# Second attention: score products in four pieces, with output products between them

## The chip, the cores and the metric

One Trainium2 chip, eight cores. Each core runs the same program on its eighth of the batch (16 of 128 sequences of 64 tokens) and the cores exchange nothing. The metric is the device time of the slowest core in microseconds; every time below is in microseconds unless marked otherwise.

## The reference

Two layers, each a gated cross attention and a gated mixture of experts, on x of 128 x 64 x 128 with a context of the same shape:

```
x = x + tanh(g_xattn[0]) * attention0(layernorm(x), ctx, ctx)    # 16 heads of 8
x = x + tanh(g_ffn[0])   * experts0(layernorm(x))                # 32 experts of 64, top 8, and a shared one
x = x + tanh(g_xattn[1]) * attention1(layernorm(x), ctx, mask)   # 16 heads of 64, with a key mask
x = x + tanh(g_ffn[1])   * experts1(layernorm(x))                # 8 experts of 512, top 2
```

The change is in the third line:

```
q = x @ Wq.T;  k, v = split(context @ Wkv.T)
sim = einsum(q, k) * 64**-0.5;  sim = where(mask, sim, -max)
attn = softmax(sim);  out = einsum(attn, v)
return out @ Wout.T + b_out
```

## The kernel before

A core holds 1024 tokens as 8 tiles of 128. The second attention (`attention_1`) works on pairs of tiles, so four pairs, i = 0 to 3. Query and key weights are multiplied together ahead of time (M), value and output weights too (N), so that for each pair there are these steps:

- z, the normalized x of a pair, is transposed by TensorE (`fa.turn_z`, L327), and split into a high part by ScalarE (`high_part`, L334) and a low part by VectorE (`low_part`, L338).
- G = M z for 16 heads: `make_g` makes two heads with six products (L345 to L347), `keep_g` on ScalarE stores them (L352). The G of pair i+1 is made while pair i is attended to.
- The scores: `score(i, t)` for tile t of the pair. It has two halves, each with one product that adds the mask (L1371) and eight products with G as weights and 64 context columns in full f32, which the trace lists as 16 rows (L1377). So a pair has four such quarters.
- The softmax of one tile: VectorE takes maximum and difference (`softmax_shift`, L1214, L1216), ScalarE the exponential (L1327), VectorE the sum and its reciprocal (`denominators`, L1221, L1223), GpSimd the division in two halves (`normalize`, L1166).
- `turn_probs(i, t)`: TensorE transposes the probabilities in two halves of four (L1385); ScalarE and VectorE split them (`turned_high` L1303, `turned_low` L1227).
- U = context times probabilities, eight times three products for a pair (`make_u`, L1360 to L1362), split by ScalarE and VectorE (`u_high` L1296, `u_low` L1232).
- The output product of pair i-1, `output`: 16 heads by three products (L1393 to L1395), 48 in all, into one bank. Then bias (`output_turned`, L1307), transposing back (`turn_y`, L1401) and `update` of x (L1204).

Each engine runs its own queue in program order, and semaphores tie the queues together. The order in which G and U alternate on TensorE and ScalarE is written out by hand (`FIRST`, `MIDDLE`, `LAST`, with a bank for each step; pairs 1 and 2 use `MIDDLE`); "position" below counts in these lists. In pairs 1 and 2 VectorE's order is: z of pair i+1, shift of tile 0, low part of z, shift of tile 1, denominators of tile 0, denominators of tile 1, then the low parts. In pairs 0 and 3 the denominators of tile 0 come ahead of the shift of tile 1. TensorE's order in pairs 1 and 2 is: score(i,0), transposed z of pair i+1, score(i,1), all 48 output products of pair i-1, turn_probs(i,0), two G, turn_y, turn_probs(i,1), then G and U in turn. In pair 3 it is: score, transposed z for the experts, score, 24 output products, turn_probs(3,0), 24 output products, the router's logits, turn_y, turn_probs(3,1), eight U. In pair 0 four G come ahead of all scores. GpSimd also splits the next stage's expert weights between its divisions (L1177, L1179).

Of the kernel before, what the change touches and what calls it, by code (L numbers as in the profile page):

```python
# [25 lines left out]
P = 128  # L26
B, S, D = 128 // CORES, 64, 128
# [1070 lines left out]
def attention_1(nc, s, a):  # L1098
# [7 lines left out]
    with ExitStack() as ctx:  # L1106
# [18 lines left out]
        for_experts = work[:, 1, :]  # L1125
# [67 lines left out]
        def _(dve):  # L1193
# [49 lines left out]
            for i in range(N):  # L1243
# [3 lines left out]
                if last:  # L1247
                    f1.normalize(dve, 0)
                softmax_shift(i, 0)
                if 0 < i < N - 1:  # L1250
                    fa.low_part(dve, i + 1, turned)
# [12 lines left out]
                if i > 0:  # L1264
                    turned_low(i, 0)
                    if last:
                        f1.compare_logits(dve, 0, for_experts)
                    turned_low(i, 1)
                if 0 < i < N - 1:
                    update(i - 1)  # L1270
# [21 lines left out]
        def _(act):  # L1292
# [12 lines left out]
            def output_turned(k):  # L1305
                act.wait_ge(out_mm, 2 * k + 2)
# [11 lines left out]
            for i in range(N):  # L1318
                last = i == N - 1
                context_high(i)  # L1320
                if 0 < i < N - 1:
                    fa.high_part(act, i + 1, turned)
# [17 lines left out]
                for position, (kind, bank) in enumerate(order(i)):  # L1340
                    c = made_before(i, position, kind)
                    if i > 0 and position == (0 if last else 2):
# [14 lines left out]
        def _(pe):  # L1357
# [6 lines left out]
            def score(i, t):  # L1364
                if i > 0:
                    pe.wait_ge(pT_ready, 4 * i - 1 + t)
                if t == 0:
                    if i > 0:
                        pe.wait_ge(u_ready, 8 * i - 8 + read_before(i - 1, 3, len(order(i - 1)), "U"))
                for half in range(2):  # L1370
                    pe.matmul(scores[:, t, 4 * half:4 * half + 4, :, :].rearrange("p r b j -> p r (b j)"), s.ones[:, :],  # L1371
                              s.mask_add[:, 2 * i + t, :].unsqueeze(1).broadcast_to([1, 4, P]), start=True, stop=False,
                              skip_group_check=True)
                    for r in range(4 * half, 4 * half + 4):
                        for b in range(2):
                            at = (2 * i + t) * P + b * S
                            last = pe.matmul(scores[:, t, r, b, :], fa.g[:, r, 2 * t + b, :, :].rearrange("p h i -> p (h i)"),  # L1377
                                             s.ctxT[:, at:at + S], start=False, stop=True, skip_group_check=True)
                last.then_inc(scores_mm, 1)
# [9 lines left out]
            def output(k, half):  # L1389
                pe.wait_ge(u_ready, 8 * k + 4 * half + 4)  # L1390
                n_hi, n_lo = s.mn_hi[:, HEADS * D:], s.mn_lo[:, HEADS * D:]
                for h in range(8 * half, 8 * half + 8):
# [3 lines left out]
                last.then_inc(out_mm, 1)  # L1396
# [416 lines left out]
```

## Time and profile before

| | |
|---|---|
| median of 3 runs | 453.25 us (450.73 to 454.85) |
| span of the profiled execution, slowest core (3) | 450.7 us |
| spans of all cores | 435.3 to 450.7 us |
| TensorE products busy on core 3 | 394.1 us, 87% |
| VectorE, ScalarE, GpSimd busy | 309.6, 232.2, 192.2 us |

The profile is of one execution. Its own time is not listed apart from its span of 450.7, which lies at the fastest run shown (450.73). In the profile a row of the timeline has the start in us from the span's start, the duration, the engine (PE is TensorE, DVE VectorE, ACT ScalarE, POOL GpSimd), the line of the kernel, the operation, what it writes and reads, and in brackets the idle time of its engine before it with what ended it. A row of sums by stretch has the stretch, its length, the busy time of PE, PEld (weight loads), DVE, ACT and POOL with the number of instructions, the mean granted TensorE clock (1.00 is 2.4 GHz, 0.50 is 1.2 GHz), and the share and rate of the DMA. Ends of TensorE products are modelled and reach into the next product, so intervals between products are read from their starts.

### The profile page before, as it was taken

How to read it: one execution, taken by the hardware profiler on the slowest of the kernel's cores; microseconds unless marked ns; L12 is line 12 of the kernel's file. 1: busy time of each engine (PE TensorE's matmuls, PEld its weight loads, DVE VectorE, ACT ScalarE, POOL GpSimd, SP SyncE). 2: the span in 40 equal slices, each digit the busy share in tenths (PEclk: the TensorE clock that was granted, in tenths of full speed). 3: DMA queues.
4: the chain of work that ended last, by engine and by line, in shares of the span. 5: the costliest groups of instructions: out<-in, count | busy, mean ns of one | idle time of the engine just before them, and what ended most of it. 6: DMA issues, size and time to landing. Idle time of an engine off the chain costs nothing. (4 is left out here: it accounts for less than half of the span.)

```text
span 450.7 us, 6189 instructions; the slowest of 8 cores (435.3 to 450.7 us)
## 1 busy us (share of the span) xinstructions
PE 394.1 (87%) x2144; PEld 310.3 (69%) x2144; DVE 309.6 (69%) x599; ACT 232.2 (52%) x398; POOL 192.2 (43%) x149
## 2 busy tenths in 40 slices
PE   2556887759999999998999999899889897999996
PEld 1445666536766667787789889779776674767774
DVE  2519578978587585565647737765868998767874
ACT  2453886614745445525712812722446565667662
POOL 2025253704545543311715504601805564666673
PEclk9969899669999999995858957976999899899999
DMA  6950111000000000020110210110000000000000
GB/s 169 198 178 16 45 60 60 1 1 0 2 1 1 1 0 2 0 95 0 48 47 1 55 41 0 47 48 1 0 2 0 0 2 1 0 1 23 1 1 23
DMA packets 5145, 13.21 MB, mean 29 GB/s; under 512 B 1641, under 2 KB 2306, under 8 KB 4858
## 3 DMA queue, kind: packets, MB, share of 16 engines
q1 hardware_dynamic: 3530, 8.56, 7.1%
q0 software_dynamic: 1152, 4.19, 3.0%
q8 instruction: 17, 0.28, 0.3%
q10 hardware_dynamic: 432, 0.07, 0.1%
q14 instruction: 14, 0.11, 0.1%
HBM read 12.29 MB, written 0.52 MB: 28 GB/s over the span
## 5 line engine op out<-in xcount | busy, mean ns | idle before, releaser
L1517 POOL TENSOR_TENSOR e_hidden_lo<-e_hidden,e_hidden_hi 128x512 fp32r<-128x512 f32 x48 | 65.3, 1368 | 53.6 <-ACT e_hidden_hi L1602 52.7
L949 POOL TENSOR_TENSOR e_hidden_lo<-e_hidden,e_hidden_hi 128x512 fp32r<-128x512 f32 x32 | 41.9, 1309 | 56.3 <-ACT e_hidden_hi L962 56.0
L1613 ACT ACTIVATE e_active<-e_up,b_sb 128x512 f32<-128x512 f32 x64 | 43.5, 685 | 19.6 <-PE e_up L1570 19.5
L1646 DVE TENSOR_TENSOR e_hidden<-e_spread,e_active 128x512 f32<-128x512 f32 x64 | 42.5, 688 | 14.9 <-ACT e_active L1613 11.3
L1166 POOL TENSOR_TENSOR a_probs<-a_probs,a_rden 128x512 f32<-128x512 f32 x16 | 17.2, 1098 | 72.4 <-DVE a_rden L1223 72.4
L1377 PEld LDWEIGHTS a_scores<-ctxT_sb,fa_g 128*128 128x128 f32 x256 | 44.1, 268 | 4.9 <-issue 4.9
L1377 PE MATMUL a_scores<-ctxT_sb,fa_g 128*128 128x64 f32 x256 | 46.8, 359 | 0.0
L1029 DVE TENSOR_TENSOR e_raised<-e_up,e_gated 128x512 f32<-128x512 f32 (+1 forms) x34 | 23.4, 688 | 24.8 <-PE e_up L876 18.1
L1602 ACT ACTIVATE e_hidden_hi<-e_hidden 128x512 fp32r<-128x512 f32 x48 | 29.9, 625 | 15.9 <-DVE e_hidden L1646 15.9
L972 ACT ACTIVATE e_gated<-e_gate 128x512 f32<-128x512 f32 (+1 forms) x34 | 20.1, 593 | 25.1 <-PE e_gate L876 25.1
L962 ACT ACTIVATE e_hidden_hi<-e_hidden 128x512 fp32r<-128x512 f32 x34 | 21.3, 628 | 21.4 <-DVE e_hidden L1011 21.2
L1327 ACT ACTIVATE a_probs<-a_probs 128x1024 f32<-128x1024 f32 x8 | 8.5, 1057 | 41.4 <-DVE a_probs L1216 41.4
L1568 PE MATMUL e_up<-zT_hi,w_hi 128*128 128x512 f32 x64 | 27.8, 435 | 1.1 <-PEq L1106 1.1
L456 POOL TENSOR_TENSOR a_probs<-a_probs,a_rden 128x1024 f32<-128x1024 f32 x8 | 15.2, 1902 | 29.9 <-DVE a_rden L512 29.9
L1214 DVE TENSOR_REDUCE a_top<-a_scores 128x16 f32<-128x1024 f32 x8 | 9.8, 1225 | 25.3 <-PE a_scores L1377 25.3
L1570 PE MATMUL e_up<-zT_hi,w_lo 128*128 128x512 f32 x64 | 25.8, 403 | 0.0
L1569 PE MATMUL e_up<-zT_lo,w_hi 128*128 128x512 f32 x64 | 25.7, 401 | 0.0
L726 PE MATMUL a_scores<-a_kz,a_qm 128*128 128x256 f32 x64 | 19.1, 451 | 3.2 <-ACT a_qm L604 3.2
L1011 DVE TENSOR_TENSOR e_hidden<-e_spread,e_raised 128x512 f32<-128x512 f32 x32 | 21.7, 678 | 0.0
L1393 PE MATMUL late<-a_u_hi,mn_hi 128*128 128x256 f32 x64 | 20.3, 317 | 0.0
L1649 DVE CAST e_hidden_hi<-e_hidden 128x512 fp32r<-128x512 f32 x16 | 19.0, 1190 | 1.5
L874 PE MATMUL e_up<-zT_hi,w_hi 128*128 128x512 f32 (+1 forms) x34 | 19.8, 583 | 0.0
(294 smaller groups left out, 1120.0 us busy)
## 6 DMA issues: line engine op xcount, KB each, us to landing
a_staging<-in_w_moe POOLq DMA_DIRECT2D x8, 512.0 KB, 3.9
a_staging<-in_w_moe SPq DMA_DIRECT2D x5, 640.0 KB, 4.6
fa_g<-in_wq SPq DMA_DIRECT2D x1, 512.0 KB, 10.1
fa_g<-in_wk SPq DMA_DIRECT2D x1, 512.0 KB, 11.0
fa_g<-in_wv SPq DMA_DIRECT2D x1, 512.0 KB, 12.6
fa_g<-in_wo SPq DMA_DIRECT2D x1, 512.0 KB, 16.4
ctx_sb<-in_ctx SPq DMA_DIRECT2D x1, 512.0 KB, 11.9
out<-x_sb SPq DMA_DIRECT2D x2, 256.0 KB, 2.0
```

Of the source, the lines that this page charges most:

```text
L949: pool.tensor_tensor(hidden_lo[:, g % RING, :], hidden[:, g % RING, :], hidden_hi[:, g % RING, :].bitcast(F32), ALU.subtract).then_inc(hid ...
L962: act.activation(hidden_hi[:, g % RING, :], hidden[:, g % RING, :], ACT.Copy, bias=0.0).then_inc(hidden_hi_ready, 1)
L1011: dve.tensor_tensor(hidden[:, g % RING, :], spread[:, j % 2, :], raised[:, g % 2, :], ALU.mult).then_inc(hidden_ready, 1)
L1029: dve.tensor_tensor(raised[0:m, g % 2, :], up[0:m, g % 2, :], gated[0:m, g % 2, :], ALU.mult).then_inc(raised_ready, 1)
L1377: last = pe.matmul(scores[:, t, r, b, :], fa.g[:, r, 2 * t + b, :, :].rearrange("p h i -> p (h i)"), s.ctxT[:, at:at + S], start=False, st ...
L1517: pool.tensor_tensor(hidden_lo[:, q % RING, :], hidden[:, r, :], hidden_hi[:, q % RING, :].bitcast(F32), ALU.subtract).then_inc(lo_by_pool, 1)
L1568: pe.matmul(up[:, q % 4, :], w_hi, z_hi, start=True, stop=False)
L1569: pe.matmul(up[:, q % 4, :], w_hi, z_lo, start=False, stop=False)
L1570: pe.matmul(up[:, q % 4, :], w_lo, z_hi, start=False, stop=True).then_inc(up_mm, 1)
L1602: act.activation(hidden_hi[:, q % RING, :], hidden[:, q % 4, :], ACT.Copy, bias=0.0).then_inc(hi_ready, 1)
L1613: act.activation(active[:, q % 4, :], up[:, q % 4, :], ACT.Gelu, bias=s.b1[:, q:q + 1]).then_inc(active_ready, 1)
L1646: dve.tensor_tensor(hidden[:, r, :], spread[:, e % 2, :], active[:, r, :], ALU.mult).then_inc(hidden_ready, 1)
```

## The change

`score` takes a half as an argument and does one quarter; `output` takes a range of heads. In pairs 1 and 2 TensorE now first waits for and transposes z of pair i+1 (into another bank, `next_z`), and then goes: quarter, heads 0 to 3, quarter, heads 4 to 7, quarter, heads 8 to 10, quarter, heads 11 to 15, turn_probs(i,0). Pair 3 is like that, with the experts' z transposed behind head 7, heads 11 to 13, turn_probs(3,0), heads 14 and 15, logits. In pair 0 one G stands ahead of each quarter. The second turn_probs and its high part move from position 2 to 4, VectorE's low part of z moves ahead of the shift of tile 0, and `update` of the pair before goes between the two low parts of the probabilities.

```diff
--- before.py
+++ after.py
@@ -1122,7 +1122,7 @@
         scores = ps("scores", [P, 2, 8, 2, S])
         work = ps("work", [P, 3, 512])
         late = s.late
-        for_experts = work[:, 1, :]
+        for_experts, next_z = work[:, 1, :], work[:, 2, 0:2 * P]
         out_sum, turned = late[:, 0:2 * P], late[:, 2 * P:4 * P]
 
         c_hi_ready, c_ready = sem("c_hi_ready"), sem("c_ready")
@@ -1246,9 +1246,9 @@
                     fa.normalize(dve, i + 1)
                 if last:
                     f1.normalize(dve, 0)
+                if 0 < i < N - 1:
+                    fa.low_part(dve, i + 1, next_z)
                 softmax_shift(i, 0)
-                if 0 < i < N - 1:
-                    fa.low_part(dve, i + 1, turned)
                 if i == 0 or last:
                     denominators(i, 0)
                 softmax_shift(i, 1)
@@ -1265,9 +1265,9 @@
                     turned_low(i, 0)
                     if last:
                         f1.compare_logits(dve, 0, for_experts)
+                    if not last:
+                        update(i - 1)
                     turned_low(i, 1)
-                if 0 < i < N - 1:
-                    update(i - 1)
                 for n in range(8):
                     u_low(i, n)
                     if last and n == 3:
@@ -1303,7 +1303,7 @@
                 act.activation(pT_hi[:, slot(m)], turned_from(m), ACT.Copy, bias=0.0).then_inc(pT_hi_ready, 1)
 
             def output_turned(k):
-                act.wait_ge(out_mm, 2 * k + 2)
+                act.wait_ge(out_mm, k + 1)
                 act.activation(yT[:, 0:2 * P], out_sum, ACT.Identity, bias=s.b_out[:, 0:1]).then_inc(yT_ready, 1)
 
             def context_high(k):
@@ -1319,7 +1319,7 @@
                 last = i == N - 1
                 context_high(i)
                 if 0 < i < N - 1:
-                    fa.high_part(act, i + 1, turned)
+                    fa.high_part(act, i + 1, next_z)
                 for t in range(2):
                     if i == 0 and t == 1:
                         turned_high(i, 0)
@@ -1339,7 +1339,7 @@
                     turned_high(i, 0)
                 for position, (kind, bank) in enumerate(order(i)):
                     c = made_before(i, position, kind)
-                    if i > 0 and position == (0 if last else 2):
+                    if i > 0 and position == (0 if last else 4):
                         turned_high(i, 1)
                     if kind == "U":
                         u_high(i, c)
@@ -1361,22 +1361,21 @@
                 pe.matmul(bank_of(bank), s.c_hi[:, t, b, :], pT_lo[:, c], start=False, stop=False)
                 pe.matmul(bank_of(bank), s.c_lo[:, t, b, :], pT_hi[:, c], start=False, stop=True).then_inc(u_mm, 1)
 
-            def score(i, t):
-                if i > 0:
+            def score(i, t, half):
+                if i > 0 and half == 0:
                     pe.wait_ge(pT_ready, 4 * i - 1 + t)
-                if t == 0:
-                    if i > 0:
+                    if t == 0:
                         pe.wait_ge(u_ready, 8 * i - 8 + read_before(i - 1, 3, len(order(i - 1)), "U"))
-                for half in range(2):
-                    pe.matmul(scores[:, t, 4 * half:4 * half + 4, :, :].rearrange("p r b j -> p r (b j)"), s.ones[:, :],
-                              s.mask_add[:, 2 * i + t, :].unsqueeze(1).broadcast_to([1, 4, P]), start=True, stop=False,
-                              skip_group_check=True)
-                    for r in range(4 * half, 4 * half + 4):
-                        for b in range(2):
-                            at = (2 * i + t) * P + b * S
-                            last = pe.matmul(scores[:, t, r, b, :], fa.g[:, r, 2 * t + b, :, :].rearrange("p h i -> p (h i)"),
-                                             s.ctxT[:, at:at + S], start=False, stop=True, skip_group_check=True)
-                last.then_inc(scores_mm, 1)
+                pe.matmul(scores[:, t, 4 * half:4 * half + 4, :, :].rearrange("p r b j -> p r (b j)"), s.ones[:, :],
+                          s.mask_add[:, 2 * i + t, :].unsqueeze(1).broadcast_to([1, 4, P]), start=True, stop=False,
+                          skip_group_check=True)
+                for r in range(4 * half, 4 * half + 4):
+                    for b in range(2):
+                        at = (2 * i + t) * P + b * S
+                        last = pe.matmul(scores[:, t, r, b, :], fa.g[:, r, 2 * t + b, :, :].rearrange("p h i -> p (h i)"),
+                                         s.ctxT[:, at:at + S], start=False, stop=True, skip_group_check=True)
+                if half == 1:
+                    last.then_inc(scores_mm, 1)
 
             def turn_probs(i, t):
                 for half in range(2):
@@ -1386,14 +1385,16 @@
                                             s.ident[:, :])
                     last.then_inc(pT_mm, 1)
 
-            def output(k, half):
-                pe.wait_ge(u_ready, 8 * k + 4 * half + 4)
+            def output(k, first, end):
+
+                pe.wait_ge(u_ready, 8 * k + (4 if end <= 8 else 8))
                 n_hi, n_lo = s.mn_hi[:, HEADS * D:], s.mn_lo[:, HEADS * D:]
-                for h in range(8 * half, 8 * half + 8):
+                for h in range(first, end):
                     pe.matmul(out_sum, n_hi[:, h * D:(h + 1) * D], u_hi[:, h, :], start=(h == 0), stop=False)
                     pe.matmul(out_sum, n_hi[:, h * D:(h + 1) * D], u_lo[:, h, :], start=False, stop=False)
                     last = pe.matmul(out_sum, n_lo[:, h * D:(h + 1) * D], u_hi[:, h, :], start=False, stop=(h == 15))
-                last.then_inc(out_mm, 1)
+                if end == HEADS:
+                    last.then_inc(out_mm, 1)
 
             def turn_y(k):
                 pe.wait_ge(yT_ready, k + 1)
@@ -1409,37 +1410,44 @@
 
             for i in range(N):
                 last = i == N - 1
+                pe.wait_ge(fa.g_ready, 8 * i + 8)
                 if i == 0:
                     pe.wait_ge(fa.zT_ready, 2)
-                    for c in range(EARLY):
-                        if c == 1:
-                            turn_experts()
-                        if order(0)[c][1] == 4:
-                            pe.wait_ge(experts_added, 1)
-                        fa.make_g(pe, c, bank_of(order(0)[c][1]))
-                pe.wait_ge(fa.g_ready, 8 * i + 8)
-                score(i, 0)
-                if 0 < i < N - 1:
+                    fa.make_g(pe, 0, bank_of(order(0)[0][1]))
+                    turn_experts()
+                    score(0, 0, 0)
+                    fa.make_g(pe, 1, bank_of(order(0)[1][1]))
+                    score(0, 0, 1)
+                    fa.make_g(pe, 2, bank_of(order(0)[2][1]))
+                    score(0, 1, 0)
+                    pe.wait_ge(experts_added, 1)
+                    fa.make_g(pe, 3, bank_of(order(0)[3][1]))
+                    score(0, 1, 1)
+                else:
+                    if not last:
+                        pe.wait_ge(u_ready, 8 * i - 8 + read_before(i - 1, 2, len(order(i - 1)), "U"))
+                        fa.turn_z(pe, i + 1, next_z)
+                    score(i, 0, 0)
                     if i > 1:
                         pe.wait_ge(x_new, i - 1)
                     else:
                         pe.wait_ge(u_ready, 7)
-                    fa.turn_z(pe, i + 1, turned)
-                if last:
-                    f1.turn_z(pe, 0, for_experts)
-                score(i, 1)
-                if 0 < i < N - 1:
-                    pe.wait_ge(fa.zT_ready, i + 2)
-                if i > 0:
-                    output(i - 1, 0)
-                if last:
-                    turn_probs(i, 0)
-                if i > 0:
-                    output(i - 1, 1)
-                if last:
-                    f1.logits(pe, 0, for_experts)
-                if 0 < i < N - 1:
-                    turn_probs(i, 0)
+                    output(i - 1, 0, 4)
+                    score(i, 0, 1)
+                    output(i - 1, 4, 8)
+                    if last:
+                        f1.turn_z(pe, 0, for_experts)
+                    score(i, 1, 0)
+                    output(i - 1, 8, 11)
+                    score(i, 1, 1)
+                    output(i - 1, 11, 14 if last else 16)
+                    if last:
+                        turn_probs(i, 0)
+                        output(i - 1, 14, 16)
+                        f1.logits(pe, 0, for_experts)
+                    else:
+                        turn_probs(i, 0)
+                        pe.wait_ge(fa.zT_ready, i + 2)
                 for position, (kind, bank) in enumerate(order(i)):
                     c = made_before(i, position, kind)
                     g_read, u_read = read_before(i, bank, position, "G"), read_before(i, bank, position, "U")
@@ -1449,6 +1457,7 @@
                         turn_probs(i, 1)
                     if i > 0 and position == (0 if last else 2):
                         turn_y(i - 1)
+                    if i > 0 and position == (0 if last else 4):
                         turn_probs(i, 1)
                     if g_read and position >= (0 if i else EARLY):
                         pe.wait_ge(fa.g_ready, 8 * i + 8 + g_read)
@@ -1463,10 +1472,10 @@
                         make_u(c, bank)
                         if last and c == 7:
                             pe.wait_ge(x_new, N - 1)
-                            output(i, 0)
+                            output(i, 0, 8)
                     elif i > 0 or position >= EARLY:
                         fa.make_g(pe, c, bank_of(bank))
-            output(N - 1, 1)
+            output(N - 1, 8, 16)
 
 
 def experts_1(nc, s, a):
```

## Rows read from the trace of the kernel before

**Rows 1.** Page, part 2: the clock TensorE was granted, in tenths, by slice.

```profile
PEclk9969899669999999995858957976999899899999
```

**Rows 2.** List of cores: span and mean granted clock.

```profile
core 3: 450.7 us, clock 0.900
core 4: 435.3 us, clock 0.936
```

**Rows 3.** Sums by stretch, core 3, one row a pair.

```profile
192.59:223.64 31.05, 29.10 (x161) 25.09 (x161) 19.26 (x43) 14.89 (x25) 10.39 (x10) 0.78 0.16 51
223.64:258.26 34.62, 34.49 (x209) 31.28 (x209) 21.34 (x30) 15.07 (x28) 15.33 (x12) 0.80 0.10 32
258.26:295.61 37.35, 35.05 (x209) 31.23 (x209) 22.98 (x42) 15.27 (x27) 12.41 (x10) 0.82 0.14 43
295.61:333.54 37.93, 36.17 (x218) 32.40 (x218) 26.89 (x50) 12.11 (x22) 11.46 (x8) 0.82 0.00 1
```

**Rows 4.** Sums by stretch, core 4: one row for each pair.

```profile
188.46:216.84 28.38, 25.26 (x160) 21.52 (x160) 19.17 (x43) 14.88 (x25) 10.40 (x10) 0.94 0.13 41
216.84:245.46 28.62, 28.47 (x209) 25.67 (x209) 19.81 (x30) 15.07 (x28) 15.00 (x12) 1.00 0.17 54
245.46:276.18 30.72, 28.81 (x208) 25.61 (x209) 22.39 (x42) 15.25 (x27) 12.75 (x11) 1.00 0.14 40
276.18:317.06 40.88, 39.23 (x218) 35.24 (x218) 26.75 (x50) 12.06 (x22) 11.22 (x8) 0.75 0.03 10
```

**Rows 5.** Sums, core 4: score blocks of pairs 1 and 3; first output products.

```profile
216.84:226.05 9.21, 9.21 (x72) 8.00 (x72) 4.72 (x8) 2.77 (x6) 2.91 (x2) 1.00 0.32 106
276.18:292.91 16.73, 16.73 (x73) 14.61 (x74) 7.05 (x15) 2.95 (x6) 2.04 (x2) 0.52 0.06 22
292.74:297.40 4.66, 4.66 (x24) 4.66 (x24) 3.71 (x4) 1.06 (x1) 0.00 (x0) 0.50 0.02 4
```

**Rows 6.** Timeline, core 3, TensorE: output products of pair 1.

```profile
238.08 0.41 PE L1395 MATMUL late<-a_u_hi,mn_lo 128*128 128x256 f32 x1
...
240.64 0.36 PE L1395 MATMUL late<-a_u_hi,mn_lo 128*128 128x256 f32 x1
...
242.52 0.28 PE L1395 MATMUL late<-a_u_hi,mn_lo 128*128 128x256 f32 x1
...
243.96 0.28 PE L1395 MATMUL late<-a_u_hi,mn_lo 128*128 128x256 f32 x1
```

**Rows 7.** Timeline, core 4: behind the score block of pair 1.

```profile
226.22 1.23 DVE L1214 TENSOR_REDUCE a_top<-a_scores 128x16 f32<-128x1024 f32 x1 [1.86 <-PE a_scores L1377]
...
230.29 3.23 POOL L1166 TENSOR_TENSOR a_probs<-a_probs,a_rden 128x512 f32<-128x512 f32 x3 [8.18 <-DVE a_rden L1223]
```

**Rows 8.** Timeline, core 4: end of pair 0.

```profile
216.51 0.40 PE L1362 MATMUL a_work<-a_pT_hi,c_lo 128*128 128x512 f32 x1
...
218.18 0.59 DVE L114 TENSOR_SCALAR fa_z<-x_sb,ln_mean,ln_rstd 128x128 f32<-128x128 f32 x2
```

**Rows 9.** Timeline, core 3, VectorE: the same z.

```profile
224.98 2.13 DVE L114 TENSOR_SCALAR fa_z<-x_sb,ln_mean,ln_rstd 128x128 f32<-128x128 f32 x2
```

**Rows 10.** Timeline, core 3: pair 3 from its last score on.

```profile
310.48 1.23 DVE L1214 TENSOR_REDUCE a_top<-a_scores 128x16 f32<-128x1024 f32 x1 [3.94 <-PE a_scores L1377]
...
318.86 0.19 DVE L279 COPY f_logit<-a_work 128x32 f32<-128x32 f32 x1 [1.00 <-PE a_work L162]
...
322.91 0.50 PE L1360 MATMUL a_scores<-a_pT_hi,c_hi 128*128 128x512 f32 x1 [1.57 <-DVE a_pT_lo L1227]
```

**Rows 11.** Timeline, core 4, TensorE: waits ahead of pair 3.

```profile
274.82 0.47 PE L1360 MATMUL a_work<-a_pT_hi,c_hi 128*128 128x512 f32 x1 [1.47 <-issue]
...
276.18 0.37 PE L1371 MATMUL a_scores<-mask_add,ones 1*128 1x512 bf16 x1 [0.42 <-DVE a_u_lo L1232]
```

**Rows 12.** Sums: first score quarter of pair 3, core 4, then 0.

```profile
276.18:278.42 2.24, 2.24 (x12) 2.00 (x13) 1.87 (x7) 0.93 (x3) 0.00 (x0) 0.68 0.42 166
...
287.99:290.23 2.24, 2.24 (x18) 1.93 (x18) 1.87 (x7) 0.92 (x3) 0.00 (x0) 1.00 0.40 165
```

## The prediction

> **What bounds the kernel now.** The page comes first: TensorE is busy for 87% of the span, so the time is TensorE's own work plus its few waits, and that work is slower where the line PEclk dips, which it does most in slices 19 to 28 of 11.3 us [rows 1]. The list of cores comes next, since the time is that of the slowest: core 3 has 450.7 us at a mean granted clock of 0.900, core 4 has 435.3 us at 0.936 [rows 2]. The changed code runs in the second attention, so I cut that stage by pair on both cores. Core 3 needs 31.05, 34.62, 37.35 and 37.93 us, together 140.95, with granted clocks of 0.78 to 0.82 [rows 3]; core 4 needs 28.38, 28.62, 30.72 and 40.88, together 128.60, and it has pairs 1 and 2 at a clock of 1.00 [rows 4]. These two cores run the same program on like data, so they are a comparison that the trace hands over: 28.62 against 34.62 is what a fall of the clock costs one pair. Outside the stage they differ by only 3 us (309.75 and 306.70), so the slowest core is the slowest because of this stage.
>
> Where does the clock fall? In the score products: core 4's score block of pair 1 takes 9.21 us at 1.00, that of pair 3 takes 16.73 us at 0.52, a difference of 7.5 us [rows 5]. The products behind it start at the low level (1.2 GHz): on core 3 twelve output products (four heads) take 240.64-238.08 = 2.56 us, and 243.96-242.52 = 1.44 us once the clock is back, so one costs 0.213 or 0.120 us [rows 6]. That is what the edit goes for. What matters is what else it moves.
>
> **Part 1: 33 output products go ahead of the end of the scores (pairs 1 and 2).** Of 48 products (16 heads by 3) only 15, heads 11 to 15, stay behind the last score piece. After that piece VectorE runs maximum and shift of the second tile and only then, in an order that the diff leaves alone, the denominators of the first; on core 4 its maximum starts at 226.22, GpSimd's normalizing at 230.29, and 1.08 us later (3.23/3) the first half can be transposed, so at about 231.4 [rows 7]. Today TensorE has 48 x 0.12 = 5.8 us of output products there, from 226.05 up to 231.8, and so waits for next to nothing. Afterwards it has 15 x 0.12 = 1.8 us, to 227.85, and idles 3.5 us. The G products begin no earlier (the second half of the division is GpSimd's, 1.08 us behind the first, either way). The 33 products are paid ahead and nothing comes back: 33 x 0.12 = +4.0 us a pair.
>
> **Part 2: the next pair's transposed z in front of the first score.** TensorE's queue is in order, and the new first instruction of a pair waits for the normalized z, which VectorE makes after the last u_low. On core 4 the last product of pair 0 starts at 216.51, so it ends at about 216.75, and z's two operations run from 218.18 to 218.77, behind the last u_low: the wait is 2.0 us [rows 8]; all the pair's scores, output pieces and so its whole softmax are queued behind it. Today the scores start at 216.84. On core 3 the two operations took 2.13 us beside GpSimd's w_lo instead of 0.59 [rows 9], which would make it 3.5 as the other end; I take 2.0, the row without that overlap. ScalarE's high part and VectorE's low part follow within 1 us and are done before the first softmax step needs VectorE, so they cost nothing; the cover is the two score quarters and eight heads in between.
>
> **Part 3: the rest of the moves.** turn_probs(i,1) with its high part goes from position 2 to 4 behind one G and one U. Its result is wanted by the third U, with two G and one U between; its own path of eight transposes and two splits is about as long as those: 0, at most +1 a pair. update(i-1) slips between the two splits: a small step of VectorE in slack, 0. f1.turn_z of the last pair moves back behind eight heads, its z is early: 0. No DMA moves.
>
> **Part 4: pair 0.** G products and scores alternate, the same work; the first tile's maximum comes earlier. Core 3 spent 31.05 us here, core 4 28.38 with less of the low level [rows 3, 4]. If the clock holds, core 4's time less up to 1.5 us (its transposes came late after slow G products) is to be had: -4.1 on core 3, between 0 and -4.2.
>
> **Part 5: the last pair.** Here the denominators are early, so heads 11 to 15 and the transposes follow without a wait, but the third U hangs on VectorE: on core 3 it waited 1.57 us for a_pT_lo, at the end of a chain of c_lo, pT_lo, the router's logits (for which VectorE idled 1.00) and their comparing [rows 10]. The earlier logits can give back that 1.0 us. From the last score, just ahead of VectorE's maximum at 310.48, to that U at 322.91 it is 12.6 us now, 11.6 then; behind it 10.63 us to the stage's end at 333.54, unchanged. With a full clock: 9.2 + 4.0 + 11.6 + 10.6 = 35.4 against 37.93, -2.5.
>
> **Sum at a full clock**, slowest core: pair 0 -4.1; pair 1 28.62+4.0+2.0 = 34.6 against 34.62, 0; pair 2 30.72+6.0 = 36.7 against 37.35, -0.7; pair 3 -2.5. Together -7.3 us: a span of 443.4. So even then only core 3's lost clock is bought back, and a core like 4 gets slower by 12 us in pairs 1 and 2.
>
> **Does the clock stay full?** The pieces as such should help: products at 0.12 us each interrupt every score piece. But both new waits are idle time, and the trace shows what idle time ahead of scores does. Before pair 3 core 4 idles 1.47 us and then 0.42 us, 1.9 us within 2.9 [rows 11]. The first quarter of the scores behind that (2.24 us) has a mean granted clock of 0.68 on core 4, and it is below 1.00 on five of the eight cores; the other three have 1.00, core 0 for one [rows 12]. The new wait of 2.0 us in front of the scores of pairs 1 and 2, followed by just such a quarter, should do the same: about 5 in 8 for each core and pair, and the old wait stands ahead of pair 3. Once low, the clock comes back late: core 3's uninterrupted output products were still slow up to that at 240.64 [rows 6], and core 4's had 0.50 over their first 4.66 us [rows 5]. A piece of four heads is 2.56 us at that level with a slow score piece behind it; so I expect a block that starts low to remain low most times, about 5 in 10 for each block in all. Its price: 7.5 for the scores and 33 x (0.213-0.120) = 3.1 for the products, 10.6 us; 0 at the other end. The 3.5 us of idle time in part 1 is longer than any wait of this stage; I expect the clock low behind it in each of pairs 1 and 2, in dense products at half speed for about 5 us, 2.4 us each (0 to 3.4), and 1.0 (0 to 3) for the like waits late in pair 3.
>
> The Trainium skill's page "TensorE: Matmul & The Clock Gate" (Part 1) says that throttled is the default state and activity releases it, which speaks for the pieces; its section on HAM oscillation says that bursts of products with waits between them start throttled again each time, which speaks against the waits. The first alone would give the fast rival below, the second in every block the slowest. The trace agrees with both: core 4 stayed at 1.00 through pair 1 and fell behind the waits of pair 3.
>
> **How the numbers follow.** The time is that of the slowest of eight cores. With about one half for each of three blocks, nearly every run has a core with two low blocks, and many one with three. Likeliest two: -7.3 + 2 x 10.6 + 2 x 2.4 + 1.0 = +19.7, a span of 470.4. The profiled execution has a span of 450.7, and the fastest run shown is 450.73; the median, 453.25, stands 2.5 above. I carry the 2.5 over: **472.9 us**. What this measurement can tell from no change is about 1%, 4.5 us.
>
> **Rivals.** (a) Three low blocks, the change doing nothing for the clock: +10.6, 483.5; chance 0.2. Core 3 was low in all four pairs already. (b) One low block: 462.3; 0.14. (c) No low block but the waits' own cost (4.8 and 1.0): 451.8, the same as before; 0.14. (d) Faster: the clock stays full through both waits and all pieces on every core, 443.4 + 2.5 = 445.9; 0.12. Its place is the first score piece behind the z wait: if that has a granted clock of 1.00 on the slowest cores of pairs 1 and 2, and the G products behind the 3.5 us wait too, this wins; each block that falls takes 10.6 back, and one is enough to lose it. For it speaks that three of eight cores kept 1.00 through a quarter after 1.9 us; against it, that it needs all of them. The forecast has 0.4. Range: (c) to (a) with the bounds of the small terms, 451 to 486; it leaves out (d). Faster by over 1% 0.12, within 1% 0.14, slower 0.74.
>
> **What would show it.** TensorE idle about 2.0 us before each of pairs 1 and 2, released by fa_z; idle about 3.5 us before turn_probs(1,0) and (2,0), released by GpSimd; the time from the last score to the first G unchanged at a full clock; granted clock below 0.6 in two score blocks of the slowest core; pair 0 about 27 us; core 4's like (fast before) no longer 13 us ahead in this stage. I am wrong if score blocks with pieces between them keep 1.00 after the z wait, or if a low block recovers inside its first piece.

## The result, and the profile after it

The changed kernel takes 466.60 us (median of 4, 464.87 to 470.59) against 453.53 us before: a ratio of 1.028, 95% interval 1.020 to 1.036. It is slower by 2.8%. The forecast was 472.9 us, with a range of 451 to 486. The profiled execution took 468.16 us. Some executions, of every kernel, have the cores of one die at a lower clock: the ratios here leave those out and the medians do not, and the profiled executions of experiments 2, 4 and 5 are of that kind, so their rows are read only for what happens in and around a block.

The clock by slice, the row that answers to [rows 1]:

```profile
PEclk9967989779999999999655955799889999999999
```

The list of cores, for [rows 2]:

```profile
core 2: 466.3 us, clock 0.898
core 3: 459.0 us, clock 0.918
core 4: 460.4 us, clock 0.915
core 5: 449.9 us, clock 0.937
```

Core 2 is now the slowest. More telling is the rest: seven of the eight cores have 458.0 us or more, where core 4 had 435.3 before. The low clock is no longer one core's bad luck. Slices 10 to 19 now hold nines, pair 0 among them, and the low digits of this stage are in slices 20 to 22 and 24 to 26 (of 11.7 us), the score blocks of pairs 1 and 2.

Sums by stretch on core 2, one row a pair, from the first G product (for [rows 3]), and then its score blocks of pairs 1, 2 and 3, from the first mask product to the last score (for [rows 5]); the columns are those of the groups before:

```profile
193.52:220.12 26.60, 23.80 (x160) 19.91 (x160) 19.06 (x43) 14.61 (x25) 10.41 (x10) 1.00 0.14 43
220.12:265.87 45.75, 41.78 (x209) 37.41 (x208) 19.70 (x29) 14.76 (x27) 15.29 (x12) 0.66 0.12 37
265.87:314.20 48.33, 41.72 (x209) 36.84 (x208) 22.98 (x41) 14.90 (x27) 12.39 (x10) 0.72 0.09 31
314.20:350.75 36.55, 33.55 (x219) 29.10 (x218) 26.12 (x52) 12.22 (x22) 11.31 (x8) 0.91 0.00 1
...
222.65:244.52 21.87, 21.87 (x103) 19.66 (x103) 2.87 (x3) 1.44 (x2) 2.48 (x2) 0.55 0.08 25
268.40:291.49 23.09, 23.09 (x103) 20.88 (x103) 2.88 (x3) 1.44 (x2) 0.00 (x0) 0.52 0.00 1
314.80:328.31 13.51, 13.51 (x106) 12.15 (x107) 7.05 (x15) 2.95 (x6) 2.04 (x2) 1.00 0.01 1
```

Pairs 0 and 3 are as forecast and faster than they were; pairs 1 and 2 lose 11.1 and 11.0 us. Their blocks hold 103 products each and TensorE is busy throughout, so nothing in them waits: they are slow because the clock is. Core 1 has the same 103 products at either level:

```profile
224.52:237.61 13.09, 13.09 (x103) 11.78 (x103) 2.87 (x3) 1.44 (x2) 2.52 (x2) 1.00 0.14 41
260.82:284.26 23.44, 23.44 (x103) 21.23 (x103) 2.87 (x3) 1.44 (x2) 0.00 (x0) 0.51 0.00 1
```

Where core 2's clock fell shows in the same sums of its pair 1, cut at 224.90, 2.25 us into the block:

```profile
222.65:224.90 2.25, 2.25 (x19) 2.02 (x19) 0.42 (x1) 0.38 (x1) 1.96 (x2) 1.00 0.03 7
224.90:244.52 19.62, 19.62 (x86) 17.64 (x86) 2.45 (x2) 1.06 (x1) 0.53 (x1) 0.50 0.09 27
```

The first quarter is still at 1.00; all the rest, with nearly all of the eleven heads of output products in it, is at 0.50. What stands just ahead of these blocks, and behind them, is new. The timeline of core 2 (for [rows 7] and [rows 8]): z and its transposes ahead of pairs 1 and 2, and the first transposes of the probabilities behind both blocks, with GpSimd's normalizing in pair 1:

```profile
221.57 0.59 DVE L114 TENSOR_SCALAR fa_z<-x_sb,ln_mean,ln_rstd 128x128 f32<-128x128 f32 x2
222.31 0.41 PE L327 MATMUL a_work<-ident_sb,fa_z 128*128 128x128 f32 x2 [2.02 <-DVE fa_z L114]
...
248.76 4.41 POOL L1166 TENSOR_TENSOR a_probs<-a_probs,a_rden 128x512 f32<-128x512 f32 x4 [23.34 <-DVE a_rden L1223]
249.85 0.69 PE L1384 MATMUL a_scores<-ident_sb,a_probs 128*128 128x128 f32 x2 [1.96 <-POOL a_probs L1166]
...
268.06 0.41 PE L327 MATMUL a_work<-ident_sb,fa_z 128*128 128x128 f32 x2 [2.01 <-DVE fa_z L114]
...
296.82 0.47 PE L1384 MATMUL a_scores<-ident_sb,a_probs 128*128 128x128 f32 x1 [2.59 <-POOL a_probs L1166]
```

The two waits of the prediction are there: 2.02 and 2.01 us for z ahead of the scores, and a wait for GpSimd behind them. Block by block over all eight cores: pair 0 has 1.00 everywhere; pair 1 has 1.00 on one core, 0.88 on two (14.5 us), 0.79 on four (16.2) and 0.55 on core 2; pair 2 has 1.00 on core 5 and 0.51 to 0.53 (22.9 to 23.4 us) on the other seven; pair 3 has 1.00 everywhere. Below, a low block is one with a mean of 0.56 or less.

### The profile page after: what moved, and what is told of

It reads as the page before. It is cut to its first block and busy times, and to the rows that moved or that the text cites. A ratio compares the mean times of both kernels' runs of the same rounds, so it can differ in the third digit from the quotient of the medians.

```text
span 466.3 us, 6191 instructions; the slowest of 8 cores (449.9 to 466.3 us)
## 1 busy us (share of the span) xinstructions
PE 401.0 (86%) x2144; PEld 314.0 (67%) x2144; DVE 309.7 (66%) x599; ACT 231.9 (50%) x398; POOL 191.4 (41%) x149
## 5 line engine op out<-in xcount | busy, mean ns | idle before, releaser
L1375 PEld LDWEIGHTS a_scores<-ctxT_sb,fa_g 128*128 128x128 f32 x256 | 40.6, 249 | 4.9 <-issue 4.9
L1375 PE MATMUL a_scores<-ctxT_sb,fa_g 128*128 128x64 f32 x256 | 43.1, 339 | 0.0
L1029 DVE TENSOR_TENSOR e_raised<-e_up,e_gated 128x512 f32<-128x512 f32 (+1 forms) x34 | 23.4, 689 | 25.3 <-PE e_up L876 18.6
L456 POOL TENSOR_TENSOR a_probs<-a_probs,a_rden 128x1024 f32<-128x1024 f32 x8 | 15.2, 1901 | 31.1 <-DVE a_rden L512 31.1
L726 PE MATMUL a_scores<-a_kz,a_qm 128*128 128x256 f32 x64 | 21.3, 491 | 3.2 <-ACT a_qm L604 3.2
L1393 PE MATMUL late<-a_u_hi,mn_hi 128*128 128x256 f32 x64 | 23.4, 366 | 0.0
L1395 PE MATMUL late<-a_u_hi,mn_lo 128*128 128x256 f32 x64 | 22.0, 343 | 0.0
L1394 PE MATMUL late<-a_u_lo,mn_hi 128*128 128x256 f32 x64 | 21.9, 343 | 0.0
## 6 DMA issues: line engine op xcount, KB each, us to landing
fa_g<-in_wk SPq DMA_DIRECT2D x1, 512.0 KB, 10.6
fa_g<-in_wo SPq DMA_DIRECT2D x1, 512.0 KB, 14.5
```

What stands on the lines that cost most here:

```text
L1029: dve.tensor_tensor(raised[0:m, g % 2, :], up[0:m, g % 2, :], gated[0:m, g % 2, :], ALU.mult).then_inc(raised_ready, 1)
L1393: pe.matmul(out_sum, n_hi[:, h * D:(h + 1) * D], u_hi[:, h, :], start=(h == 0), stop=False)
L1395: last = pe.matmul(out_sum, n_lo[:, h * D:(h + 1) * D], u_hi[:, h, :], start=False, stop=(h == 15))
```

## The experiments

The theory: the 2.0 us wait for z in front of the first score piece drops the clock of the blocks of pairs 1 and 2, and that is the loss. Rivals: the 3.5 us wait behind the block is what costs, or the cut into pieces itself. The first two experiments remove one wait each, the third both; then single parts are put into the kernel before; the last three look for a better version and put the z step back into it.

**1. z turned later.** From the changed kernel, the turn of z moved behind the first score piece and four heads:

```
-                        fa.turn_z(pe, i + 1, next_z)      # with its wait
                     score(i, 0, 0)
                     ...
                     output(i - 1, 0, 4)
+                        fa.turn_z(pe, i + 1, next_z)      # with its wait
                     score(i, 0, 1)
```

> The changed kernel, with the next pair's z transposed behind the first score quarter and heads 0 to 3 instead of ahead of them (pairs 1 and 2). Theory (the z wait is idle time that drops the clock, the pieces hold it): the 2.1 us wait goes from both pairs and the score blocks of pairs 1 and 2 run at a granted clock of 1.00, about 13.1 us instead of 21.9 and 23.1 on the slowest core; the wait of 3.5 us behind the scores stays. Span about 466 - 4 - 19 = 443, time 443 to 448. Rival (the pieces, or the 3.5 us wait, are what drops the clock): blocks stay near 0.55 and only the 4 us of waits go, about 462.

Measured: 448.47 us, ratio to the kernel before 0.988 (0.977 to 0.998). The blocks of pairs 1 and 2 have 1.00 on all eight cores; these are the sums of core 1, the slowest (447.6 us), with the stretch between them, and from its timeline the transposes of z, now among the products without a wait, and the wait behind the block, still there:

```profile
223.81:237.12 13.31, 13.31 (x105) 11.96 (x105) 4.81 (x8) 2.76 (x6) 2.94 (x2) 1.00 0.22 73
237.12:257.82 20.70, 16.93 (x106) 15.20 (x105) 14.81 (x21) 11.92 (x21) 12.40 (x10) 0.92 0.09 27
258.11:271.40 13.29, 13.29 (x104) 11.93 (x105) 4.60 (x7) 2.64 (x5) 0.00 (x0) 1.00 0.11 38
```

```profile
227.46 0.38 PE L327 MATMUL a_work<-ident_sb,fa_z 128*128 128x128 f32 x2
...
242.45 0.66 PE L1384 MATMUL a_scores<-ident_sb,a_probs 128*128 128x128 f32 x4 [3.42 <-POOL a_probs L1166]
```

Eighteen microseconds came back for one step that now runs 3.7 us after the start of the block instead of ahead of it. The pieces alone do not lower the clock, and the 3.4 us wait behind the block leaves a mean clock of 0.92 over the 20.7 us from the last score to the end of the pair and does not spoil the next block. The theory stands. What moved is the wait together with its two transposes; that the wait counts and not they is argued from their sizes, 2.0 us against 0.34.

**2. Denominators early.** From the changed kernel, the other wait alone removed:

```
                 softmax_shift(i, 0)
+                denominators(i, 0)         # for every pair
                 softmax_shift(i, 1)
```

> The changed kernel, with the denominators of tile 0 ahead of the shift of tile 1 in pairs 1 and 2 too. Theory: the 3.5 us wait in front of turn_probs(i,0) goes, but the first U then waits for VectorE's low parts, so each pair gains 2 us of waiting and 1 to 2 us of low clock; the score blocks of pairs 1 and 2 stay low (0.5 to 0.9) because the z wait is still there. 458 to 462. Rival (that long wait is what drops the clock of the following block): blocks at 1.00 and about 442.

Measured: 475.89 us, ratio 1.048 (1.037 to 1.059): slower even than the change, a miss. The wait is gone as meant: the transposes start 1.76 us after the last score instead of 5.33 (3.2 or less behind a low block). But the blocks did not come back: all sixteen of pairs 1 and 2 are below 1.00, and nine blocks are low where the change had eight, now on fewer cores. Spans run from 447.0 to 473.6 us; the blocks of pairs 1, 2 and 3 on core 0 (473.6) and on core 4 (447.0):

```profile
223.61:245.49 21.88, 21.88 (x103) 19.67 (x103) 4.35 (x5) 1.44 (x2) 4.56 (x4) 0.55 0.09 25
265.72:288.63 22.91, 22.91 (x103) 20.70 (x103) 4.35 (x5) 1.44 (x2) 2.04 (x2) 0.53 0.05 20
309.44:334.21 24.77, 24.77 (x107) 22.24 (x107) 6.89 (x14) 3.34 (x6) 2.04 (x2) 0.50 0.03 13
```

```profile
220.54:235.09 14.55, 14.55 (x103) 12.94 (x103) 4.35 (x5) 1.44 (x2) 4.31 (x4) 0.88 0.13 37
257.00:273.09 16.09, 16.09 (x103) 14.54 (x103) 4.35 (x5) 1.44 (x2) 1.64 (x2) 0.79 0.00 1
295.44:308.95 13.51, 13.50 (x106) 12.16 (x107) 7.05 (x15) 2.97 (x6) 2.04 (x2) 1.00 0.01 2
```

Four cores have 447 to 451 us, where seven of the change had 458 or more, but cores 0 and 2 have three low blocks, the prediction's rival (a), and they set the time. In three further executions the slowest core has the same mean clock, 0.865 to 0.873, at 472.5 to 474.6 us. The third low block of these two cores has its own wait, late in pair 2; on core 0 it ends 1.55 us ahead of the block:

```profile
307.89 0.77 PE L1357 MATMUL a_work<-a_pT_hi,c_hi 128*128 128x512 f32 x1 [1.99 <-issue]
```

On core 2 a wait of 1.97 us ends 1.5 us ahead. On five of the other cores the last long wait ends 3.1 us ahead of the block, and they kept 1.00. Why this edit moved the low blocks of pairs 1 and 2 to these cores is not shown.

**3. Both.**

> Both edits together on the changed kernel. Theory: blocks at 1.00, no wait over 2 us on TensorE in pairs 1 and 2, about 7 us less than z_later plus den_early's own part: 436 to 443, faster than the kernel before by 2 to 4%. Rival (33 output products moved ahead of the scores' end are never given back): no better than z_later, 443 to 448.

Measured: 447.29 us, ratio 0.984 (0.974 to 0.994). The blocks of pairs 1 and 2 are at 1.00 on all cores, as in experiment 1, but the 3.5 us saved twice arrived only in part: the time is that of experiment 1 within the noise, and the number is the rival's. Pair 1 takes 31.1 or 32.7 us, against 33.5 to 34.1 in experiment 1: the last of the three products of its third U, 10.6 us behind the last score in experiments 7 and 8, starts here after 11.9 or 13.5, behind a wait of 2.3 us for VectorE's a_pT_lo and, in the second case, a low clock behind that wait. And the block of pair 3 fell to between 0.67 and 0.82 on five cores. The timeline of core 3, waits just ahead of it, and the block's sums:

```profile
288.68 0.47 PE L1357 MATMUL a_work<-a_pT_hi,c_hi 128*128 128x512 f32 x1 [1.87 <-issue]
...
290.04 0.58 PE L1366 MATMUL a_scores<-mask_add,ones 1*128 1x512 bf16 x1 [0.42 <-DVE a_u_lo L1232]
```

```profile
290.03:306.50 16.47, 16.46 (x106) 14.91 (x107) 7.05 (x15) 2.96 (x6) 2.04 (x2) 0.80 0.06 24
```

In the change the last long wait of pair 2 ended three microseconds ahead of that block (1.94 us, at 311.72 on core 2, block at 314.80) and all eight kept 1.00. Here 1.87 us end 1.4 us ahead of it, as on core 4 before the change [rows 11]; on the three cores that kept 1.00 the wait ends 3.1 to 3.9 us ahead.

**4. The z step alone in the kernel before.** Scores uncut, 16 heads behind them, as before; only z is turned in front of pairs 1 and 2:

```
                 pe.wait_ge(fa.g_ready, 8 * i + 8)
+                if 0 < i < N - 1:
+                    fa.turn_z(pe, i + 1, next_z)          # with its wait; its high and low parts go with it
                 score(i, 0)
```

> The kernel before, with only the z step moved to the front of pairs 1 and 2 (into the bank that the change uses); scores and output products in one piece each. Theory: 2.1 us of waiting in each of the two pairs, and their score blocks fall to a clock of 0.5 to 0.6 on nearly all cores (before: two of eight in each), 16.7 us instead of 9.2; slowest core about 453.5 + 4 + 2 x 2.5 = 462, the fast cores more than 10 us slower. Rival (the z wait costs its own length alone): 457, with blocks at 1.00 on six of eight cores as before.

Measured: 465.91 us, ratio 1.024 (1.011 to 1.037). This one moved step costs nearly as much as the whole change. All eight cores fell in both pairs (0.50 to 0.60). Core 3's timeline, with z and its transposes ahead of pair 1, and the sums of the two blocks, for which [rows 5] has 9.21 us at 1.00:

```profile
229.22 2.12 DVE L114 TENSOR_SCALAR fa_z<-x_sb,ln_mean,ln_rstd 128x128 f32<-128x128 f32 x2
...
231.49 0.66 PE L327 MATMUL a_work<-ident_sb,fa_z 128*128 128x128 f32 x2 [3.54 <-DVE fa_z L114]
```

```profile
232.08:248.64 16.56, 16.56 (x70) 14.46 (x70) 2.88 (x3) 1.44 (x2) 0.00 (x0) 0.50 0.11 33
271.42:287.36 15.94, 15.94 (x70) 14.05 (x70) 2.88 (x3) 1.44 (x2) 0.00 (x0) 0.52 0.00 1
```

The wait in pair 1 is 3.54 us since z ran beside GpSimd's w_lo, the dear end that the prediction named. On cores 1 and 5 it is 2.01 us, and their blocks fell too (0.50 and 0.60).

**5. Pair 0 alone.** The kernel before, with G products and score pieces alternating in pair 0:

```
+                        score(0, c // 2, (c % 2,))        # behind each make_g(pe, c, ...)
```

> The kernel before, with only pair 0 as in the change (one G ahead of each score quarter). Theory: the scores of pair 0 at a granted clock of 1.00 on all cores, the third U 1.5 us and more earlier behind the last score; pair 0 about 26 to 27.5 us from the first G to the last U, where the kernel before has 28 to 31. The later pairs are as before, so the slowest core gains 1 to 4: 450 to 453. Rival: no gain at the end, because the slowest core is made by the later pairs: 454.

Measured: 445.63 us, ratio 0.979 (0.970 to 0.988), more than I expected. Pair 0 on core 3, for the first of [rows 3] (31.05 us at 0.78):

```profile
193.79:220.37 26.58, 23.78 (x160) 19.88 (x160) 19.07 (x43) 14.64 (x25) 10.40 (x10) 1.00 0.15 43
```

Its block, G and scores together, took 11.26 us at 1.00 on all eight cores. This is a good part of the change, buried under the z step. Pair 0 itself is 4.5 us shorter on this core; the ratio gives some 9 us, and no row here accounts for the rest.

**6. Pair 3 alone**, with the order of the change in the last pair only.

```
+                if last:
+                    score(i, 0, (0,)); output(i - 1, 0, (0, 4)); score(i, 0, (1,)); ...
```

> The kernel before, with only pair 3 as in the change (score quarters with output pieces between them). No new wait stands ahead of it. Theory (pieces hold the clock where no new wait precedes them): the block of pair 3 is 13.5 us at 1.00 on all or nearly all cores, against scores alone of 14.7 to 16.8 at 0.52 to 0.61; pair 3 takes 35.5 to 36.6 us, against 38.5 to 41.6 on seven cores before. Slowest core about 3 us less: 449 to 452. Rival (the wait ahead of pair 3 drops the clock for pieces too): blocks of 20 us and more, above 458.

Measured: 451.86 us (443.95 to 453.52), against 453.21 (450.15 to 456.38) for the kernel before beside it: no difference can be told. The last long wait of pair 2 and the block, on core 1 and then on core 2:

```profile
277.73 0.47 PE L1360 MATMUL a_work<-a_pT_hi,c_hi 128*128 128x512 f32 x1 [1.34 <-issue]
...
279.09:298.77 19.68, 19.68 (x106) 17.65 (x107) 7.05 (x15) 2.96 (x6) 2.04 (x2) 0.65 0.06 21
```

```profile
282.17 0.50 PE L1360 MATMUL a_scores<-a_pT_hi,c_hi 128*128 128x512 f32 x1 [1.55 <-DVE a_u_lo L1232]
...
285.26:298.77 13.51, 13.51 (x106) 12.15 (x107) 7.05 (x15) 2.94 (x6) 2.04 (x2) 1.00 0.01 1
```

Three cores had 0.99 or 1.00, and there the wait ends 3.1 to 3.7 us ahead of the block; the other five had 0.65 to 0.89, and there it ends 1.4 us ahead. So a block cut into pieces can fall too, and lie low through several of them; behind a wait as near as that pieces are no protection, which I had expected them to be on nearly all cores.

**7. VectorE's queue in order of need.** Experiment 3, and context_low ahead of the first shift in pairs 1 to 3, the router's logits of pair 3 copied first and compared behind the second low part:

```
+                if i > 0:
+                    context_low(i)
                 softmax_shift(i, 0)
```

> Both edits on the changed kernel, and context_low of pairs 1 to 3 ahead of the first shift, and in pair 3 the router logits copied first but compared behind the second low part. Theory: what is left of waits behind the blocks (2.3, 4.2 and 3 us) hangs on VectorE's order; turn_probs(i,1) starts at about 7 us behind the last score instead of 8.5, each pair 1 to 2 us shorter: 440 to 444. Rival (the waits merely move to another releaser): 447, as with both edits alone.

Measured: 446.59 us, ratio 0.985 (0.978 to 0.992). Pair 1 takes 29.8 us on every core (31.1 or 32.7 in experiment 3), so the long waits of the pair are gone. But the time was expected at 440 to 444 and is that of experiment 3. What stands against it is the block of pair 3: below 1.00 on all eight cores (0.65 to 0.89), where pair 2 now ends in a wait of 1.9 to 2.3 us, 0 to 1.4 us ahead of it. Core 3's timeline there, and the block's sums:

```profile
282.34 0.47 PE L1361 MATMUL a_work<-a_pT_hi,c_hi 128*128 128x512 f32 x1 [2.30 <-issue]
...
283.70 0.37 PE L1370 MATMUL a_scores<-mask_add,ones 1*128 1x512 bf16 x1 [0.42 <-DVE a_u_lo L1232]
```

```profile
283.70:303.38 19.68, 19.68 (x106) 17.65 (x107) 7.80 (x17) 2.95 (x6) 2.04 (x2) 0.65 0.06 22
```

**8. And no wait late in pair 2.** Experiment 7, with the variance and root of the last layer norm taken out from among pair 2's U steps and put at the start of pair 3:

```
                 if last:
+                    s.ln.variance(dve, 0, 4)
+                    s.ln.scale(dve, 0, 4)
                     f1.normalize(dve, 0)
                     ...
                 for n in range(8):
                     u_low(i, n)
                     ...
-                    if i == N - 2 and n == 2:
-                        s.ln.variance(dve, 0, 4)      # and the steps of the root, up to n == 6
```

> As v1, and the variance and root of pairs 0 and 1 moved from the U steps of pair 2 to the start of pair 3, where VectorE waits for scores. Theory: the 1.5 to 2 us that TensorE waits late in pair 2 go, without a wait for the experts' z behind head 7: 438 to 442. Rival: that z comes late and the block of pair 3 has a wait, no gain over v1.

Measured: 438.06 us, ratio 0.965 (0.956 to 0.975): 3.5% faster than the kernel before. All 32 score blocks of the profiled execution have 1.00. At a full clock pair 1 still takes 1.2 us more than core 4 needed before the change (29.84 against 28.62 [rows 4]): the gain is that no core loses its clock in a block. Core 3, the slowest at 436.3 us: pairs 1 to 3, then the three blocks:

```profile
223.70:253.54 29.84, 29.03 (x209) 25.69 (x208) 18.26 (x29) 14.32 (x27) 13.21 (x11) 1.00 0.16 51
253.54:283.57 30.03, 29.08 (x209) 25.69 (x208) 18.34 (x29) 14.33 (x27) 11.99 (x11) 1.00 0.12 35
283.57:320.60 37.03, 32.47 (x219) 28.14 (x218) 28.54 (x64) 12.38 (x23) 12.86 (x10) 0.95 0.05 15
...
223.80:237.10 13.30, 13.30 (x105) 11.96 (x105) 7.03 (x12) 2.76 (x6) 4.58 (x4) 1.00 0.22 73
253.84:267.13 13.29, 13.29 (x104) 11.93 (x105) 6.91 (x11) 2.65 (x5) 3.13 (x4) 1.00 0.14 41
283.88:297.39 13.51, 13.51 (x106) 12.15 (x107) 9.60 (x30) 3.24 (x6) 2.88 (x4) 1.00 0.14 41
```

**9. The z step put back** in front of pairs 1 and 2 of that version, the reverse of experiment 1's diff:

> v2 with z put back in front of the first score of pairs 1 and 2, nothing else: every other wait of over 1 us in these pairs is gone. Theory (the z wait alone drops the clock of a block of pieces): 2.1 us of waiting each, and blocks of pairs 1 and 2 at 0.5 to 0.9 on most cores, 14.5 to 23 us instead of 13.3; slowest core 438 + 4 + 10 to 20 = 452 to 462. Rival (it took the waits behind the blocks too for the clock to stay low): blocks at 1.00 and 442.

Measured over 10 runs: 453.20 us (the kernel before 455.37 beside it), ratio 1.007 (0.996 to 1.018). Two waits of 2.0 us cost 1.007/0.965, 4.3% or some 19 us by the ratios, whose intervals leave 2 to 6.5% (15 us by the medians). Core 6 in pair 1, the slowest core, with the wait ahead of the block, and core 0 in pair 2:

```profile
223.12 0.41 PE L327 MATMUL a_work<-ident_sb,fa_z 128*128 128x128 f32 x2 [2.01 <-DVE fa_z L114]
...
223.47:245.35 21.88, 21.88 (x103) 19.67 (x103) 6.19 (x7) 1.44 (x2) 4.69 (x4) 0.55 0.08 25
```

```profile
253.43:276.25 22.82, 22.82 (x103) 20.61 (x103) 5.09 (x7) 1.44 (x2) 2.04 (x2) 0.53 0.08 24
```

Of the 16 such blocks five have 1.00, eight 0.79 to 0.88, and three are low, each on another core. One low block is enough to set the time.

## Why the prediction was right in its mechanism, and where it missed

- **Part 1, heads paid ahead, a wait behind the block: shown.** The first half was transposed 5.33 us after the last score on every core (5.4 in the prediction), after 3.4 us of idle at a full clock; experiment 2 removed that wait. Where the block ended at the low level, the remaining heads take longer (0.213 us a product against 0.120) and the wait shrinks to 1.96 and 2.59 us, which the sum did not use. That the clock falls behind the wait was right for pair 1 of most cores (0.84 in the stretch from the last score to the pair's end on five of them). In experiment 1, where only this wait is left, pair 1 takes 33.5 to 34.1 us against 28.62 [rows 4]: 4.9 to 5.5 us for what the sum has as 4.0 and 2.4.
- **Part 2, the z wait: shown, three times over.** 2.02 and 2.01 us, as worked out. Removing it gives back 18 us (experiment 1), adding it costs the kernel before 12 (experiment 4) and the best version 15 to 19 (experiment 9). The Trainium skill's page "TensorE: Matmul & The Clock Gate" (HAM oscillation) describes short bursts of products that start throttled again behind each wait. The trace agrees in part: behind waits of 2.0 us the clock fell in 14 of the change's 16 blocks, but no block started at the low level; on core 2 the first 2.25 us still ran at 1.00 and the fall came behind them. The wait makes a fall likely and not certain: 2 of 16 blocks kept 1.00 behind it in the change and 5 of 16 in experiment 9, and what decides a single block is not shown.
- **Part 3, the other moves:** no run takes them apart.
- **Part 4, pair 0: -4.1 was right here** (26.60 us against 26.95), and experiment 5 shows it worth 2.1% alone.
- **Part 5, pair 3: 36.55 against 36.4** (the sum's 35.4 and 1.0). But I had given its block one chance in two of being low, and it was at 1.00 on all eight cores. In the change VectorE's late wait in pair 2 ends 3 us ahead of the block. The change and experiments 1, 2, 3, 6 and 7 all cut pair 3 into pieces. Where the last wait of over 1 us ends 3.1 us or more ahead, all 27 have 0.99 or 1.00; where it ends 0 to 1.6 us ahead, 20 of 21 are lower. Experiments 8 and 9, without such a wait, have 16 of 16 at 1.00. So the block was not a coin: what the prediction lacked is how far ahead of the block the wait ends. Two of its three cores with a first quarter at 1.00 [rows 12], cores 3 and 7, have their wait 3.1 us ahead. The split by distance is counted, not set by an experiment; only the removal in experiment 8 is one.
- **The low block was mis-sized.** The step that missed is the price of 10.6 us. Against 13.09 us at 1.00, core 2's blocks cost 21.87-13.09 = 8.8 and 23.09-13.09 = 10.0. The clock fell only inside them, 2.25 and 1.0 us after their start, while core 0 of experiment 2, low from the start, took 24.77-13.51 = 11.3 us more; each microsecond of a block still at the full level saves 11.3/13.5 = 0.84 us (an estimate from these rows). That is 2.4 of the 6.3 us. The stage has 157.2 us, not 160.65: besides the blocks, the rest of pair 2 is 0.8 shorter, pair 0 0.35 shorter and pair 3 0.15 longer. Outside the stage the span has 309.1 us, 0.7 less than taken. The other 2.2 us are in the 2.5 carried from span to median: the profiled execution took 1.9 us more than its span, but the median of four lies 1.6 below it, which is spread and no mechanism.
- **How many cores.** "About 5 in 10 for each block" hid three unlike cases: 7 of 8 low in pair 2, 1 of 8 in pair 1 with six recovering inside, and none in pair 3. That a block that falls remains low was thus wrong for pair 1, and right for pair 2. That the slowest core had the two low blocks of the forecast is in part luck. The rival of no low block has its run too: experiment 1, which also lacks the two z waits, at 448.5 where the rival less 4.0 gives 447.8.

## What to carry to other kernels

Judge a moved step first by the instruction that it makes TensorE wait for, and by what kind of products stands behind: 2 us of waiting in front of score products cost up to 10 us in clock besides, while 3.4 us in front of the transposes and G products left a mean clock of 0.92. A long wait that has to be is better 3 us ahead of the score products than right ahead of them. Of eight cores the slowest counts, so a wait that lowers the clock on one core in eight is paid in full: look at the granted clock of every core's stretch, not at one core. And when a change of several parts loses, run its parts alone: here pair 0's part gains 2% and the z step loses more than that; without the z step, and with VectorE's queue in order of need, the same pieces gave 3.5%.

## What the runs showed of the hardware

A low clock was not ended here by TensorE being busy. On core 2 it stayed at 0.50 for 19.6 us of a block in which the busy time equals the stretch, output products among the scores. The same blocks without a wait in front stayed at 1.00 throughout in experiments 1, 3, 7 and 8, 64 of 64 in pairs 1 and 2. Pieces seem to help where the wait is not near: behind a wait that ends 3.1 us or more ahead of pair 3, uncut scores still fell on seven of nine cores (before the change and in experiments 4 and 5), while none of the 27 blocks in pieces is below 0.99. I had expected one answer to how a block goes on once it has fallen; there were two, 14.5 or 16.2 us with the clock back inside it and some 22 to 23 without.
